# A fused score walk with its hand-offs one slot apart and each softmax stage at a later slot, and two constant operands of VectorE read from PSUM

**Profiler page.** One profiled execution on the slowest core, in us unless ns is written; L12 is line 12 of the kernel. 1 busy time (PEld: TensorE's weight loads), 2 busy tenths in 40 slices (PEclk: granted clock), 3 DMA queues, 4 the chain that ended last, 5 costly groups with the idle time before them and its releaser, 6 DMA issues. The chain is left out here.

```text
span 25880.0 us, 312150 instructions
## 1 busy us (share of the span) xinstructions
PE 12890.0 (50%) x55406; PEld 11991.7 (46%) x55407; DVE 11198.2 (43%) x36562; ACT 3866.6 (15%) x15454; POOL 18537.3 (72%) x16795
## 2 busy tenths in 40 slices
PE   2333333677777733333335555555554444444442
PEld 2333333566666633333335555555544444444442
DVE  4555555555555555555554444444451111111112
ACT  1222222000000000000002333333321111111111
POOL 6777777677777777777756555555538888888885
PEclk6555555555555555555555555555555555555555
DMA  3222222100000022222223333333325555555555
GB/s 54 51 51 51 51 51 51 43 6 6 6 6 6 6 56 58 58 58 58 58 53 84 81 81 81 80 80 81 81 53 89 86 88 87 87 87 87 87 87 96
DMA packets 2305328, 1567.97 MB, mean 61 GB/s; under 512 B 1827144, under 2 KB 1975368, under 8 KB 2304808
## 3 DMA queue, kind: packets, MB, share of 16 engines
q1 hardware_dynamic: 1366506, 1162.56, 15.8%
q0 software_dynamic: 908352, 397.61, 15.1%
q10 hardware_dynamic: 29952, 3.42, 0.1%
HBM read 1409.83 MB, written 152.12 MB: 60 GB/s over the span
## 5 line engine op out<-in xcount | busy, mean ns | idle before, releaser
L664 POOL DMA_INDIRECT rows<-hop,idx x6656 | 6602.7, 992 | 2092.9 <-issue 2092.0
L1283 POOL DMA_INDIRECT scattered<-rows,idx x3328 | 5259.1, 1580 | 1046.5 <-issue 888.1
L813 PE MATMUL sums<-rows,onehot 128*128 128x16 f32 x13312 | 3134.2, 376 | 3966.3 <-DMA rows<-hop,idx 3833.3
L664 POOL DMA_INDIRECT rows<-nodes,idx x3328 | 3237.3, 973 | 2439.6 <-DVE bcast L1096 1496.3
L813 PEld LDWEIGHTS sums<-rows,onehot 128*128 128x128 f32 x13312 | 2963.6, 328 | 4252.2 <-DVE acc L776 2530.2
L664 POOL DMA_INDIRECT rows<-in_x,idx x3328 | 3328.6, 1000 | 1064.8 <-issue 994.1
L776 DVE TENSOR_TENSOR acc<-acc,sums 128x16 f32 (+1 forms) x9984 | 1884.6, 189 | 4846.8 <-PE sums L813 3543.4
L1322 PE MATMUL pa<-side,onehot 128*128 128x65 f32 x6656 | 1630.5, 424 | 3194.9 <-ACT side L1368 3193.5
L1322 PEld LDWEIGHTS pa<-side,onehot 128*128 128x128 f32 x6656 | 1486.8, 328 | 3329.3 <-ACT side L1368 1792.0
L813 PE MATMUL sums<-side,onehot 128*128 128x65 f32 x6656 | 1614.5, 421 | 2751.8 <-ACT side L693 2572.3
L1306 DVE TENSOR_TENSOR onehot<-bcast,src_col 128x512 f32<-128x512 f32 x832 | 576.3, 693 | 5183.7 <-PE pa L1322 5183.7
(11 more groups left out here) (250 smaller groups left out, 13108.5 us busy)
## 6 DMA issues: line engine op xcount, KB each, us to landing
bcast<-src_rows SPq DMA_DIRECT2D x832, 512.0 KB, 4.6
bcast<-lane SPq DMA_DIRECT2D x832, 512.0 KB
onehot<-in_edge_attr SPq DMA_DIRECT2D x3328, 32.0 KB
rows<-hop,idx POOLq DMA_INDIRECT x6656
scratch<-in_edge_attr SPq DMA_DIRECT2D x3328, 32.0 KB
rows<-in_x,idx POOLq DMA_INDIRECT x3328
rows<-nodes,idx POOLq DMA_INDIRECT x3328
scattered<-rows,idx POOLq DMA_INDIRECT x3328, 3.2
```

The source lines that it names most:

```text
L664: pool.indirect_dma_start(out=rows[:, k % RING, 0:width], out_offset=None, in_=table, in_offset=bass.IndirectOffsetOnAxis(ap=idx[:, k:k + ...
L813: nc.tensor.matmul(sums[:, j % SUMS, 0:width], onehot[:, j % (2 * GROUP), :], of, start=True, stop=True).then_inc(s.matmuls, 1)
L1283: pool.indirect_dma_start(out=d.scattered[t], out_offset=bass.IndirectOffsetOnAxis(ap=idx[:, k:k + 1], axis=0), in_=rows[:, k % RING, 0:FX ...
```

**Starting point.**

| what | before |
| --- | --- |
| median of 3 runs | 25870.35 us |
| the profiled execution, its span | 25881.81 us, 25880.0 us |
| GpSimd, TensorE, VectorE, ScalarE busy | 18537.3, 12890.0, 11198.2, 3866.6 us |
| gather of the weighted walk: mean, count | 1000 ns, 3328 |
| gather of the two hops: mean, count | 992 ns, 6656 |
| gather of the score walk: mean, count | 973 ns, 3328 |
| score walk, 18100 to 18600 us: PE, DVE, ACT, POOL busy | 299.25, 236.97, 153.52, 286.90 us |
| the same stretch: granted clock, DMA share | 0.50, 0.34 |

**Computes.**

```python
# layer 0: weighted sum over the edges
x = layernorm(x + segment_sum(x[src] * edge_weight[:, None], dst))
# layer 1: two hops with degree norms
z = segment_sum((x @ W1)[src] * norm[:, None], dst) + b1
x = layernorm(x + segment_sum((z @ W2)[src] * norm[:, None], dst) + b2)
# layer 2: attention with two heads
h_edge = ((x[src] + edge_attr) @ W).reshape(-1, 2, 64)
s = einsum('ehd,hd->eh', h_edge, attn_l) + er[dst]
s = where(s > 0, s, 0.2 * s)
ex = exp(s - segment_max(s, dst)[dst])
alpha = ex / segment_sum(ex, dst)[dst]
h = segment_sum(h_edge * alpha[..., None], dst).mean(axis=1)
x = layernorm(x + relu(batchnorm(h)))
# layer 3: edges normed by row, softmax over src, scattered to src
x = layernorm(x + xn + segment_sum(a[:, None] * xn[col], row))
```

**Patch.** In the score walk the one-hot of `er` is made one slot ahead, the product of `er` is added to the score one slot later, and the sums of a heading group go into the accumulator one slot after their product. The gathers now wait for `edge_sums` (the three sums that read the gathered rows) in place of the finished score; ScalarE fills the indices of the gathers once the gathers before them have landed. The softmax stages stand at later slots, and behind the heading part on TensorE and ScalarE; `LAG` is 11 in place of 8; the transposes of the softmax go to the bank `hist`. In the walks that gather, the row of lane numbers is copied once to PSUM (`pb`) and read there, and so are the two vectors with which the weighted walk multiplies the bonds. One more load of lane rows follows the score walk, for the one-hot that is now made ahead.

```diff
-LAG = 8
+LAG = 11
...
+        lanes_near = pb[:, 0:P]
+        v_near = pb[:, P:P + 2 * F]
...
+        def vectors_to_psum():
+
+            with nc.Block() as block:
+                @block.scalar
+                def _(act):
+                    nc.scalar.copy(v_near, v_rows[:, 0:2, :].rearrange("p h f -> p (h f)")).then_inc(s.act, 1)
+                    n.act += 1
+                    act.wait_ge(s.act, n.act)
+
+        def lanes_to_psum():
+
+            with nc.Block() as block:
+                @block.scalar
+                def _(act):
+                    nc.scalar.copy(lanes_near, lanes_free[:, :]).then_inc(s.act, 1)
+                    n.act += 1
+                    act.wait_ge(s.act, n.act)
+
...
                         if k % GROUP == 0:
                             pool.wait_ge(freed, free)
-                            pool.reg_add(free, free, GROUP)
+                            pool.reg_add(free, free, per_group)
...
                         nc.vector.tensor_tensor(
                             onehot[:, slot * GROUP:(slot + 1) * GROUP, :],
-                            lanes_free[:, :].unsqueeze(1).to_broadcast([P, GROUP, P]),
+                            lanes_near.unsqueeze(1).to_broadcast([P, GROUP, P]),
                             lane_col[:, at].unsqueeze(2).to_broadcast([P, GROUP, P]),
                             ALU.is_equal).then_inc(s.onehots, 1)
...
                                     dots[:, :, :, :],
                                     bond_ring[:, place:place + GROUP, :].unsqueeze(2).to_broadcast([P, GROUP, 2, F]),
-                                    v_rows[:, 0:2, :].unsqueeze(1).to_broadcast([P, GROUP, 2, F]),
+                                    v_near.rearrange("p (h f) -> p h f", h=2).unsqueeze(1)
+                                    .to_broadcast([P, GROUP, 2, F]),
                                     ALU.mult).then_inc(s.bond_dotted, 1)
...
+                                    lo, lanes_near.unsqueeze(1).to_broadcast([P, GROUP, P]),
                                     scratch[:, bass.ds(at, GROUP)].unsqueeze(2).to_broadcast([P, GROUP, P]),
                                     ALU.is_equal).then_inc(s.hist_ready, 1)
                                 for j in range(GROUP):
                                     nc.vector.tensor_scalar(
-                                        hi[:, j, :], lanes_free[:, 0:NB], scratch[:, bass.ds(at + (S + j), 1)],
+                                        hi[:, j, :], lanes_near[:, 0:NB], scratch[:, bass.ds(at + (S + j), 1)],
                                         scratch[:, bass.ds(at + (2 * S + j), 1)], ALU.is_equal, ALU.mult,
...
             with nc.Block() as block:
-                gathers(block, walk_no, d.nodes2, XW, s.scored, 0)
+                gathers(block, walk_no, d.nodes2, XW, s.edge_sums, 0, 3)
...
-                                if u == 4:
+                                if u == 6:
...
-
-                @block.vector
-                def _(dve):
-                    dve.sem_inc(s.scored, RING)
+                    sp.wait_ge(s.lane_onehots, CHUNKS_ALL * NG + 2)
+                    sp.dma_start(bcast2[:, 0, :], lane_rows[0:CHUNK, :].rearrange("s e -> (s e)")
+                                 .partition_broadcast(P)).then_inc(s.lane_loaded[0], 16)
+
...
+                    dve.sem_inc(s.scored, 2)
+                    dve.sem_inc(s.edge_sums, RING // GROUP * 3)
...
+                    dve.reg_mov(er_due, 3)
                     dve.reg_mov(matmuls_due, 8)
                     dve.reg_mov(adds_due, 8)
+                    def score_onehots(g):
+
+                        half, place = g // 2 % 2, g % 2
+                        if place == 0:
+                            dve.wait_ge(s.lane_loaded[half], lanes_due)
+                            if half == 1:
+                                dve.reg_add(lanes_due, lanes_due, 16)
+                        nc.vector.tensor_scalar(
+                            onehot2[:, place * GROUP:(place + 1) * GROUP, :].rearrange("p s e -> p (s e)"),
+                            bcast2[:, half, place * GROUP * P:(place + 1) * GROUP * P], lane_id[:, 0:1], None,
+                            ALU.is_equal).then_inc(s.lane_onehots, 1)
...
+                    score_onehots(0)
+
+                    def sums_in(chunk, g):
+
+                        if g % (RING // GROUP) == 0:
+                            blocks[0] = block_numbers(mybir.EngineType.DVE, chunk(CS, g * GROUP))
+                        for j in range(GROUP):
+                            dve.wait_ge(s.head_adds, adds_due)
+                            dve.reg_add(adds_due, adds_due, 1)
+                            to = acc[:, bass.ds(blocks[0][(g * GROUP + j) % RING], 1), :].rearrange("p o f -> p (o f)")
+                            nc.vector.tensor_tensor(to, to, sums[:, (g * GROUP + j) % SUMS, 0:2 * FX],
+                                                    ALU.add).then_inc(s.head_adds, 1)
+
+                    def rescale(chunk):
+
+                        first_block = block_numbers(mybir.EngineType.DVE, chunk(CS), 1)[0]
+                        dve.wait_ge(s.soft_act, chunk(4, 2))
+                        dve.wait_ge(s.head_adds, adds_due)
+                        dve.wait_ge(s.rescaled, chunk(1, 14))
+                        to = acc[:, bass.ds(first_block, 1), :].rearrange("p o (h f) -> p (o h) f", h=2)
+                        nc.vector.tensor_tensor(to, to, straddle[:, 3:5].unsqueeze(2).to_broadcast([P, 2, FX]),
+                                                ALU.mult).then_inc(s.rescaled, 1)
+                        dve.wait_ge(s.rescaled, chunk(1, 15))
+
                     def slot(chunk, g, scoring, softening, heading):
                         hc, hg = headed(chunk, g)
+                        first = chunk.i is None and chunk.number == 0 and g == 0
+                        last = not scoring and softening and g == 0
+                        if (scoring or last) and not first:
+                            dve.wait_ge(s.er_ready, er_due)
+                            dve.reg_add(er_due, er_due, 1)
+                            place = slice((g - 1) % NG * GROUP, (g - 1) % NG * GROUP + GROUP)
+                            to = raw[:, (chunk.number if g else chunk.number - 1) % 2, :, place]
+                            dve.wait_ge(s.edge_sums, chunk(3 * NG, 3 * g + 12))
+                            nc.vector.tensor_tensor(
+                                to, to, pa[:, (g + 1) % 2 * 512:(g + 1) % 2 * 512 + 2 * GROUP]
+                                .rearrange("p (s h) -> p h s", h=2),
+                                ALU.add).then_inc(s.scored, 1)
                         if scoring:
-                            half, place = g // 2 % 2, g % 2
-                            if place == 0:
-                                dve.wait_ge(s.lane_loaded[half], lanes_due)
-                                if half == 1:
-                                    dve.reg_add(lanes_due, lanes_due, 16)
-                            dve.wait_ge(s.er_ready, chunk(NG, g + 1))
-                            nc.vector.tensor_scalar(
-                                onehot2[:, place * GROUP:(place + 1) * GROUP, :].rearrange("p s e -> p (s e)"),
-                                bcast2[:, half, place * GROUP * P:(place + 1) * GROUP * P], lane_id[:, 0:1], None,
-                                ALU.is_equal).then_inc(s.lane_onehots, 1)
+                            score_onehots(g + 1)
                         if chunk.i is None and chunk.number == 0 and g < 14:
                             nc.vector.memset(acc[:, g * NB // 14:(g + 1) * NB // 14, :], 0.0).then_inc(s.rescaled, 1)
                         if chunk.i is None and chunk.number == 1 and g == LAG - 1:
                             nc.vector.tensor_tensor(
-                                onehot[:, 0:GROUP, :], lanes_free[:, :].unsqueeze(1).to_broadcast([P, GROUP, P]),
+                                onehot[:, 0:GROUP, :], lanes_near.unsqueeze(1).to_broadcast([P, GROUP, P]),
                                 lane_col[:, 0:GROUP].unsqueeze(2).to_broadcast([P, GROUP, P]),
                                 ALU.is_equal).then_inc(s.head_onehots, 1)
                         if heading:
-                            if hg % (RING // GROUP) == 0:
-                                blocks[0] = block_numbers(mybir.EngineType.DVE, hc(CS, hg * GROUP))
                             dve.wait_ge(s.head_matmuls, matmuls_due)
                             dve.reg_add(matmuls_due, matmuls_due, GROUP)
                             head_onehots(hc(CS, (hg + 1) * GROUP), (hg + 1) % 2)
+                            if not (chunk.i is None and chunk.number == 1 and g == LAG):
+                                sums_in(*((hc, hg - 1) if hg else (hc.before(1), NG - 1)))
+                            if hg == 0:
+                                rescale(hc)
                         if scoring:
```

(116 more changed lines are left out.)

**After the run.** Run time went down by 7.1%.

The changed kernel takes 24043.64 us (median of 4 runs, 24037.97 to 24046.31) against 25868.41 us for the kernel before on the same chip (4 runs, 25859.46 to 25883.51): a ratio of 0.9294, 95% interval 0.9278 to 0.931, or 1825 us less. Of the profiled execution the span is 24044.2 us against 25880.0 us.

What follows compares the result with a forecast made beforehand. The score walk was taken to be bound by a chain of hand-offs, not any engine's work. Gains of 1340 + 450 - 10 = 1780 us, less 50 kept back, gave 24,140 us, range 23,980 to 24,480.

Steps and rivals of the forecast that it cites:

- The score walk: Walk whose slot VectorE's in-slot waits for two TensorE products set; once opened, GpSimd's gathers pace it: 4220 us, 1340 less.
- The sum of gains: Whole kernel: 1340 us from the score walk plus 450 from fewer gather collisions, less 10 of cost, makes 1780 us.
- 50 in reserve: Whole kernel: 50 us of the summed gain held back for slots in which the engines still wait for each other.
- "a little" less: Score walk: about 1.27 us a gather with issue, less an unsized amount for fewer collisions.
- The collisions of gathers with VectorE's reads: Weighted walk and hops: operands in PSUM end most gather delays; 200 us, 200 in first hop, some 50 in second.
- The term for the hops: Hops: fewer collisions bring about 200 us in the first, some 50 in the second, whose twin search keeps its operands.
- the 10 us of cost that did not show: Score walk: three more slots of drain were to cost about 10 us.
- The way to the other side: Score walk: later softmax stages and shorter bond-load lead stall slots to 7.3 us; kernel about 25,950 us; chance of slower 0.02.

**Why the prediction was right.**

- Direction and size: 24,140 us was predicted with 23,980 to 24,480 as range; 24,043.64 us was measured. The sum of gains had been 1,780 us less 50 in reserve, and 1825 us were measured.
- The score walk: the prediction said that no engine's work fills the old slot of 6.72 us (5563.9 us over 832 slots are 6.69, a slip that changes nothing), that VectorE's waits for TensorE's two products inside one slot set it, and that GpSimd's four gathers with their issue would set it next, at 4220 us for the walk. Measured: 4216.2 us, 5.07 us a slot, GpSimd's waits for VectorE down from 1192.6 to 48 us in the windows read. **The main cause of the outcome is this one closed round trip between VectorE and TensorE** in each old slot: TensorE made its products behind VectorE's one-hot, VectorE added the sums behind both products, and its next one-hot stood behind those additions. With both hand-offs put back into their own slot, everything else as changed, the score walk took 5382.6 us again and the kernel 25,219.8 us. That is 1166 of the walk's 1348 us, and of the kernel's 1825.
- That the walk came within 4 us of 4220 is partly luck. The prediction took the mean gather of 973 ns from the old, longer slot and counted on "a little" less through the operands in PSUM. With these operands in SBUF and all else as changed, the mean gather was 996 ns in the faster walk, and the walk took 4327.9 us, 102 us more than in a kernel of the same chip that read them from PSUM (4226.1 us). So the shorter slot made the collisions dearer, by (0.996 - 0.973) x 3328 = 77 us, 10 of them that chip's slower gathers, and the operands in PSUM took 102 us off again: two effects that the sum did not have, and that nearly cancel.
- What in the change opens the loop: the prediction named both hand-offs and the earlier release of the ring together. The runs showed that one is enough. With only the product of er put back the kernel took 24,058.7 us, with only the sums put back 24,064.5 us, and the old kernel with nothing but the later sums (and the lag of 11) took 24,690.8 us in place of 25,924.2 on the same chip, its score walk 4357.8 in place of 5563.9 us. So the two waits, 612.6 and 1157.6 us in the old trace, weren't two costs. Release and softmax stages aren't needed for the pace: that kernel had neither. Nor is a gain from them seen beyond it: the whole change without the operands in PSUM took 0.9515 of the time of the kernel before, and the old kernel with the later sums alone 0.9522, within each other's interval (0.95 to 0.9531, 0.9506 to 0.9538).
- The collisions of gathers with VectorE's reads: predicted 200 us in the weighted walk, 200 in the first hop and 50 in the second; measured 188.5 us and, for both hops, 298.5 us. With the operands read from SBUF again the kernel took 24,694.6 us, 636 us more than a kernel of the same chip that read them from PSUM, and the longest gathers were back at 1473 ns. The term for the hops was the one mis-sized, by 50 us. By the means of the gathers the first hop gained (1.013 - 0.943) x 3328 = 233 us and the second (0.971 - 0.951) x 3328 = 67 us. The first hop makes two one-hots of 512 elements back to back, and now that both read the lane numbers from PSUM the longest gather of that hop takes 965 ns.
- The Trainium skill, page "SBUF — State Buffer", section "Who interferes with whom", says that a VectorE instruction with two SBUF inputs contends with a GpSimd instruction that reads SBUF, because its second input comes through the read interface that both share. The runs agree: a gather that started under such a comparison took 1.38 us, and one that started under a comparison of the same size with the lane numbers in PSUM 0.94 us.
- The prediction kept 50 us back for slots in which engines still wait for each other. The profile has 48 us of such waits of GpSimd in the score walk, but 4216.2 us hold them already and the estimate of 4220 was met. This reserve and the 48 us more of the hops are in the main the 96 us between 24,140 and 24,044. The smaller differences nearly cancel: 11 us less in the weighted walk, 8 us more in the score walk, and the 10 us of cost that did not show (all the rest of the span changed by 1.1 us), against the 11 us by which the two profiled executions lie further apart than the medians. The way to the other side, that the later stages and the shorter lead of the bond loads would stall the slots, did not happen: the wait that VectorE has now is for the gathers (932.8 us).

**What to carry to other kernels.**

Where engines in program order hand work to and fro within one slot, look for the closed loop and count its round trip, not the waits one by one: opening it at one point may be all that is needed, and the second wait then disappears by itself or is free. Before moving more, read what the next engine's pace is (here four gathers with their issue, 5.07 us), for that is where the gain ends. Here one hand-off moved in the old kernel brought 1233 us; moving the second one, the softmax stages and the release of the ring too brought nothing more that could be seen. And where GpSimd issues the gathers and sets the pace, a constant operand of VectorE that is read thousands of times can be put in PSUM: here copies of two small operands gave 636 us.

**What the runs showed of the hardware that had not been expected.**

- Collisions cost more in the shorter slot: with the operands in SBUF, the mean gather of the score walk was 973 ns in the old kernel and 1005 ns in the old kernel with one hand-off opened, by their profiles; the median was 944 ns in both. The slot had shrunk from 6.7 to 5.2 us. Counted in the two traces, of the 3328 gathers 545 took over 1.0 us in the old kernel and 716 in the other, and 29 and 250 took over 1.2 us: more gathers are held up, and above all for longer. Why they are held longer was not tested.
- A comparison with a pointer scalar got a little slower when its 98 lane numbers came from PSUM: four in a row took 1.23 us after and 1.05 us before, the mean of one 371 against 350 ns. The Trainium skill, page "VectorE: DVE Perf Modes", section "Why PSUM operands drop a tier", says that an operand in PSUM rules out the mode that reads one tensor through both SBUF ports; the rows agree in direction, though whether this instruction was in that mode before was not tested. In the hop this did not show in the time: VectorE isn't the bound there, and the hops became 298.5 us shorter. The two comparisons of 512 elements, with two tensor inputs, did not slow down in that hop: 692 and 688 ns before, 692 and 681 after.
- TensorE's granted clock was 0.50 to 0.51 of full speed, the lower of its two levels, in the stretches of the score walk read before and after, although its busy time rose from 299.25 us in 500 (18100 to 18600 us of the old trace) to 379.12 us in 500 (16000 to 16500 us of the new one).
